# Attention with all keys resident: first loads in quarters, weights ahead of x, and the first block's scores with their shift rows last

### What does this kernel compute?

```python
# x: 1 x 1024 x 128, ctx_768: 1 x 6404 x 96, 8 heads of 64
x = x + L0_xattn(layernorm(x), ctx_768)
x = x + L0_ffn(layernorm(x))

def xattn(x, context):
    q, k, v = x @ Wq, context @ Wk, context @ Wv         # in 8 heads
    attn = softmax(einsum('bihd,bjhd->bhij', q, k) * SCALE)
    return einsum('bhij,bjhd->bihd', attn, v) @ Wo + bo

def ffn(x, ...):                                         # once per token
    ft = sigmoid(x @ wf.T + c0 @ uf.T + bf)
    it = sigmoid(x @ wi.T + c0 @ ui.T + bi)
    gt = tanh(x @ wc.T + c0 @ uc.T + bc)
    c = ft * c0 + it * gt
    return tanh(x @ wo.T + c @ uo.T + bo)
```

### Which lines change?

The first chunk of the context (8 tiles) comes in four transfers, by half of the partitions and half of the tiles, two from SyncE's queue and two from ScalarE's; TensorE waits for each half of the tiles. On SyncE's queue Wv and Wk now stand ahead of x. The high and low parts of Wv are made before those of Wk, and both before GpSimd works on x. `v_products` makes its two products with `ctx_hi` before it waits for `ctx_lo`. VectorE makes `context_low(0)` to `(2)` before or between the parts of the first layer norm, and comes to the second half of x after `context_low(4)`. In the first block both steps' score products are made as soon as each bank is free, and the `shift` rows are added to both last; the maxima of group 1 move between them.

```diff
 sync:
+            for n in range(2):
+                sp.dma_start(ctx_raw[0:DH, n * FIRST:(n + 1) * FIRST, :],
+                             keys[0:DH, n * FIRST:(n + 1) * FIRST, :]).then_inc(load_first[n], 16)
+            sp.dma_start(Wv_raw, Wv).then_inc(load_wv, 16)
+            sp.dma_start(Wk_raw, Wk).then_inc(load_wk, 16)
             sp.dma_start(x_raw[:, 0:QT, :], x[0].rearrange("(n p) d -> p n d", p=P)[:, 0:QT, :]).then_inc(load_x[0], 16)
-            sp.dma_start(Wk_raw, Wk).then_inc(load_wk, 16)
-            sp.dma_start(Wv_raw, Wv).then_inc(load_wv, 16)
             sp.dma_start(Wq_raw, Wq).then_inc(load_wq, 16)
...
 gpsimd:
+            pool.wait_ge(w_hi, 1)
+            pool.tensor_tensor(Wv_lo[:, :], Wv_raw, Wv_hi[:, :], ALU.subtract).then_inc(pool_w, 1)
+            pool.wait_ge(w_hi, 2)
+            pool.tensor_tensor(Wk_lo[:, :], Wk_raw, Wk_hi[:, :], ALU.subtract).then_inc(pool_w, 1)
             centre(0, ln_step)
             square(0, ln_step)
-            pool.wait_ge(w_hi, 1)
-            pool.tensor_tensor(Wk_lo[:, :], Wk_raw, Wk_hi[:, :], ALU.subtract).then_inc(pool_w, 1)
-            inverse_root(0, QT, ln_step, 0)
-            normalise(0, ln_step)
-            pool.wait_ge(w_hi, 2)
-            pool.tensor_tensor(Wv_lo[:, :], Wv_raw, Wv_hi[:, :], ALU.subtract).then_inc(pool_w, 1)
             pool.wait_ge(w_hi, 3)
             pool.tensor_tensor(WqD_lo[:, :, :, :], Wq_raw.rearrange("p (h a d) -> p h a d", h=HEADS, a=1)
                                .broadcast_to([P, HEADS, 2, DH]), WqD_hi[:, :, :, :], ALU.subtract).then_inc(pool_w, 1)
+            inverse_root(0, QT, ln_step, 0)
+            normalise(0, ln_step)
+            v_low(0)
             centre(1, ln_step2)
             square(1, ln_step2)
-            v_low(0)
...
 tensor, v_products:
-                taken("C", V_TILES[i][-1] // CT)
+                pe.wait_ge(ring_hi, high("C", V_TILES[i][-1] // CT))
                 for a, t in enumerate(V_TILES[i]):
-                    chi, clo = [c[0:DC, t * P:(t + 1) * P] for c in (ctx_hi, ctx_lo)]
+                    chi = ctx_hi[0:DC, t * P:(t + 1) * P]
                     pe.matmul(b[:, a, :], chi, Wv_hi[:, :], start=True, stop=False)
                     pe.matmul(b[:, a, :], chi, Wv_lo[:, :], start=False, stop=False)
+                taken("C", V_TILES[i][-1] // CT)
+                for a, t in enumerate(V_TILES[i]):
+                    clo = ctx_lo[0:DC, t * P:(t + 1) * P]
                     m = pe.matmul(b[:, a, :], clo, Wv_hi[:, :], start=False, stop=True)
...
 tensor, the first block (unshifted and shifted are the two halves of scores):
+            def first_scores():
+
+                assert [use(u[0], int(u[1:]))[0] for u in ("M23", "M24", "M25", "V23")] == list(range(DEPTH))
+                taken("M", 23)
+                unshifted(0)
+                taken("M", 24)
+                unshifted(1)
+                taken("M", 25)
+                taken("Q", 1)
+                max_pair(1, 0)
+                taken("V", 23)
+                minus_max_rows(0)
+                shifted(0)
+                shifted(1)
...
                 if block_n == 0:
-                    for what in RING[-DEPTH:]:
-                        taken(what[0], int(what[1:]))
-                    minus_max_rows(0)
-                if not final:
-                    max_pair(g + 1, 2 * b)
-                scores(2 * block_n)
-                scores(2 * block_n + 1)
+                    first_scores()
+                else:
+                    if not final:
+                        max_pair(g + 1, 2 * b)
+                    scores(2 * block_n)
+                    scores(2 * block_n + 1)
...
 scalar:
-            for g in range(FIRST_LOADS):
+            for n in range(2):
+                act.dma_start(ctx_raw[DH:P, n * FIRST:(n + 1) * FIRST, :],
+                              keys[DH:P, n * FIRST:(n + 1) * FIRST, :]).then_inc(load_first[n], 16)
+            for g in range(1, FIRST_LOADS):
                 act.dma_start(ctx_raw[:, g * CT:(g + 1) * CT, :],
                               keys[:, g * CT:(g + 1) * CT, :]).then_inc(load_ctx[g], 16)
...
-            act.wait_ge(load_wk, 16)
-            act.copy(Wk_hi[:, :], Wk_raw).then_inc(w_hi, 1)
-            context_high(0)
             act.wait_ge(load_wv, 16)
             act.copy(Wv_hi[:, :], Wv_raw).then_inc(w_hi, 1)
+            context_high(0)
+            act.wait_ge(load_wk, 16)
+            act.copy(Wk_hi[:, :], Wk_raw).then_inc(w_hi, 1)
             context_high(1)
...
 vector:
+            context_low(0)
             dve.wait_ge(load_x[0], 16)
             layer_norm_mean(x_raw, 0, QT, ln_step, 0)
+            context_low(1)
+            context_low(2)
             layer_norm_var(x_sq[:, 0:QT, :], 0, QT, ln_step, 0)
-            context_low(0)
-            context_low(1)
-            dve.wait_ge(load_x[1], 16)
-            layer_norm_mean(x_raw, QT, 2 * QT, ln_step2, 0)
-            context_low(2)
             first_keys_low(0)
             context_low(3)
             context_low(4)
+            dve.wait_ge(load_x[1], 16)
+            layer_norm_mean(x_raw, QT, 2 * QT, ln_step2, 0)
             x_low(0)
```

More of the change, by code:

```diff
@@ L48 @@
 FIRST_LOADS = 3
+FIRST = CT // 2
 LN_STEPS = 8
@@ L271, in build @@
         load_wv = sem("load_wv")
+        load_first = [sem(f"load_first{n}") for n in range(2)]
         load_ctx = [sem(f"load_ctx{n}") for n in range(GROUPS)]
@@ L534, in context_turned @@
                 b = turn("C", g)
-                pe.wait_ge(load_ctx[g], 16 if g < GROUPS - 1 else 48)
+                if g > 0:
+                    pe.wait_ge(load_ctx[g], 16 if g < GROUPS - 1 else 48)
                 for j in range(min(CT, TILES - g * CT)):
+                    if g == 0 and j % FIRST == 0:
+                        pe.wait_ge(load_first[j // FIRST], 32)
                     m = pe.transpose(b[0:DC, j // 4, (j % 4) * P:(j % 4 + 1) * P], ctx_raw[:, g * CT + j, :],
@@ L625, in first_keys @@
                 if n == 0:
-                    pe.wait_ge(pool_w, 1)
+                    pe.wait_ge(pool_w, 2)
                 for a, c in enumerate(range(2 * n, min(2 * n + 2, CHUNKS))):
@@ L641, in v_products @@
                 if i == 0:
-                    pe.wait_ge(pool_w, 2)
+                    pe.wait_ge(pool_w, 1)
+                pe.wait_ge(ring_hi, high("C", V_TILES[i][-1] // CT))
+                for a, t in enumerate(V_TILES[i]):
+                    chi = ctx_hi[0:DC, t * P:(t + 1) * P]
+                    pe.matmul(b[:, a, :], chi, Wv_hi[:, :], start=True, stop=False)
+                    pe.matmul(b[:, a, :], chi, Wv_lo[:, :], start=False, stop=False)
                 taken("C", V_TILES[i][-1] // CT)
                 for a, t in enumerate(V_TILES[i]):
-                    chi, clo = [c[0:DC, t * P:(t + 1) * P] for c in (ctx_hi, ctx_lo)]
-                    pe.matmul(b[:, a, :], chi, Wv_hi[:, :], start=True, stop=False)
-                    pe.matmul(b[:, a, :], chi, Wv_lo[:, :], start=False, stop=False)
+                    clo = ctx_lo[0:DC, t * P:(t + 1) * P]
                     m = pe.matmul(b[:, a, :], clo, Wv_hi[:, :], start=False, stop=True)
@@ L735, in scores @@
             def scores(step):
-                g = step // STEPS
                 if is_seeded(step):
@@ L744, in scores, with unshifted @@
                     pe.wait_ge(p_ready, step - 1)
+                unshifted(step)
+                shifted(step)
+            def unshifted(step):
                 product(step, 0, q_hi, True)
@@ L747, in scores, with shifted @@
                 product(step, 0, q_lo, False)
+            def shifted(step):
+                g = step // STEPS
                 if step % STEPS == 0:
@@ L1010, in v_high @@
                     act.copy(prob[:, s:s + 2, :], b[:, :, :]).then_inc(ring_free[use("V", i)[0]], 1)
+            act.wait_ge(load_wv, 16)
+            act.copy(Wv_hi[:, :], Wv_raw).then_inc(w_hi, 1)
+            context_high(0)
             act.wait_ge(load_wk, 16)
             act.copy(Wk_hi[:, :], Wk_raw).then_inc(w_hi, 1)
-            context_high(0)
-            act.wait_ge(load_wv, 16)
-            act.copy(Wv_hi[:, :], Wv_raw).then_inc(w_hi, 1)
             context_high(1)
```

### What does the profiler show before the change?

The page is one execution under the profiler, slowest core; times in us unless marked ns, Lnnn a source line. Parts: engine busy times, 40 slices in busy tenths (PEclk is TensorE's granted clock), DMA queues, the critical chain, the costliest instruction groups (busy, mean ns, idle before and its releaser), DMA issues.

```text
span 916.4 us, 31483 instructions
## 1 busy us (share of the span) xinstructions
PE 884.6 (97%) x14407; PEld 537.0 (59%) x14439; DVE 606.4 (66%) x652; ACT 708.1 (77%) x804; POOL 820.9 (90%) x465
## 2 busy tenths in 40 slices
PE   6998999999999999999999999999999999999996
PEld 4333665666666665656666566666566656666663
DVE  4975766676766767676766667676666767675534
ACT  5986878788777778787787778787787878787874
POOL 6697998999899998999999998999999988999793
PEclk8997999999999999999999999999999999999998
DMA  8000000000000000000000000000000000000000
GB/s 210 1 1 2 2 2 2 3 2 2 3 3 3 3 2 3 2 3 2 3 1 3 2 3 2 3 2 3 2 2 3 3 2 3 25 3 2 2 2 24
DMA packets 8028, 7.86 MB, mean 9 GB/s; under 512 B 1432, under 2 KB 6808, under 8 KB 7896
## 3 DMA queue, kind: packets, MB, share of 16 engines
q1 hardware_dynamic: 7464, 4.67, 2.0%
q10 hardware_dynamic: 432, 1.18, 0.4%
HBM read 5.33 MB, written 0.52 MB: 6 GB/s over the span
## 4 chain that ended last, share of the span: by engine, by line
PE 72%; POOL 17%; DVE 7%; ACT 3%; issue 1%; DMA 1%; DVEq 0%; ACTq 0%; POOLq 0%
PE sc L731 21%; POOL prob_lo L492 15%; PE accs L768 10%; PE mx L580 9%; PE accs L770 8%; PE accs L773 8%; PE sc L751 4%; DVE part_max L1279 4%; PE accs L564 2%; ACT prob L1076 2%; POOL V L445 1%; PE accs L566 1%; PE accs L568 1%; DVE o_norm L1381 1%; PE accs L807 1%
## 5 line engine op out<-in xcount | busy, mean ns | idle before, releaser
L492 POOL TENSOR_TENSOR prob_lo<-prob 128x1024 bf16<-128x1024 f32 (+1 forms) x411 | 754.1, 1865 | 63.6 <-ACT prob L1076 61.3
L1279 DVE TENSOR_REDUCE part_max<-mx 128x1 f32<-128x1024 f32 x368 | 450.0, 1223 | 225.9 <-PE mx L580 225.4
L1076 ACT ACTIVATE prob<-sc 128x1024 f32<-128x1024 f32 (+1 forms) x416 | 397.0, 1006 | 136.2 <-PE sc L751 136.1
L768 PE MATMUL accs<-V,prob 128*128 128x65 bf16 x3264 | 306.0, 193 | 7.3 <-POOL prob_lo L492 5.2
L770 PE MATMUL accs<-V,prob 128*128 128x64 bf16 x3264 | 304.1, 194 | 0.0
L768 PEld LDWEIGHTS accs<-V,prob 128*128 128x128 bf16 x3264 | 228.2, 98 | 62.4 <-issue 33.7
L731 PE MATMUL sc<-q_hi,K 64*128 64x512 bf16 (+1 forms) x1664 | 246.2, 375 | 0.0
L770 PEld LDWEIGHTS accs<-V,prob 128*128 128x128 bf16 x3264 | 232.2, 97 | 0.2
L773 PE MATMUL accs<-V,prob_lo 128*128 128x65 bf16 x3264 | 231.2, 193 | 0.0
L1094 ACT CAST sc<-shift 128x1024 f32<-128x1024 bf16 (+1 forms) x187 | 183.3, 980 | 5.9
L731 PE MATMUL sc<-q_lo,K 64*128 64x512 bf16 (+1 forms) x832 | 157.0, 374 | 0.0
(11 more groups left out here) (242 smaller groups left out, 518.8 us busy)
## 6 DMA issues: line engine op xcount, KB each, us to landing
V<-in_ctx_dram ACTq DMA_DIRECT2D x3, 384.0 KB, 6.2
V<-in_ctx_dram SPq DMA_DIRECT2D x3, 384.0 KB, 8.2
V<-in_x_dram SPq DMA_DIRECT2D x2, 256.0 KB, 7.3
K<-in_L_xattn_Wo_dram SPq DMA_DIRECT2D x2, 256.0 KB, 9.5
ctx_lo<-in_x_dram SPq DMA_DIRECT2D x1, 512.0 KB, 4.7
V<-in_L_xattn_Wq_dram SPq DMA_DIRECT2D x1, 256.0 KB, 7.5
out_dram<-xnT_lo SPq DMA_DIRECT2D x1, 256.0 KB, 2.4
out_dram<-V SPq DMA_DIRECT2D x2, 128.0 KB, 1.9
```

The costliest lines, as they stand in the source:

```text
L492: pool.tensor_tensor(prob_lo[:, s, :], prob[:, s, :], prob_hi[:, s, :], ALU.subtract).then_inc(lo_pool, 1)
L768: pe.matmul(acc4[:, qt, :], hi, V[:, off:off + DH + 1], start=t == 0 and qt == 0, stop=False, skip_group_check=True)
L1076: act.activation(p, sc[step % 2][:, :, 0:score_columns(step)], ACT.Exp, scale=SCALE).then_inc(p_ready, 1)
L1279: return dve.tensor_reduce(part_max[:, qts[0], piece:piece + 1], b[:, :, :], AX.XY, ALU.max)
```

### What were the times without the change?

| what | value |
|---|---|
| median of three runs | 914.69 us |
| profiled execution, its time and its span | 918.18 us, 916.4 us |
| TensorE (PE) busy | 884.6 us, 97% |
| GpSimd (POOL) busy | 820.9 us, 90% |
| ScalarE (ACT) busy | 708.1 us, 77% |
| VectorE (DVE) busy | 606.4 us, 66% |
| mean granted clock of TensorE | 0.987 |
| engines' chain that ended last | PE 72%, POOL 17%, DVE 7%, ACT 3% |

### What was predicted before the run?

TensorE, busy 97% of the span, paces the kernel from the first block on; about 2.3 us from the start and 3 us from the first block, together 5.3 off 914.7, give 909.4 us, range 905.5 to 913.2 us.

### What happened to the run time?

Faster: a run takes 0.58% less time than it did.

The changed kernel takes 910.1 us (median of six runs, 909.76 to 910.31); the kernel before took 914.6 us beside it (six runs, 913.53 to 916.54). The ratio is 0.9942, with a 95% interval of 0.9926 to 0.9959: 0.6% faster. Run again, beside the kernel before (median 915.92 us, 17 runs, 912.35 to 918.67), it took 910.03 us (six runs, 909.6 to 910.47), ratio 0.9933 (0.9917 to 0.9948). The changed kernel's times lie within 0.9 us of each other in either set; those of the kernel before spread over 3 to 6 us.

A forecast was written before the change was run, and what follows sets the result against it.

The forecast's parts named there:

- the start: Prologue: V products start 2 to 3 us sooner and the second layer norm lets GpSimd go sooner; about 2.3 us.
- the first block: First block: score products run under the last maxima, first products with V 2 to 4 us sooner; taken as 3 us.
- The V products start 2 to 3 us sooner: Prologue: with weights first and high products before the low context, TensorE's V products start 2 to 3 us sooner.
- VectorE loses its 3.51 us wait for the second half of x: Prologue: VectorE no longer waits 3.51 us for x's second half, behind which the third chunk's low part stood.
- The second mean takes back some 0.9 us: Prologue: the second mean, now inside VectorE's full stretch, takes some 0.9 us from the start's gain.
- In the first block the score products run under the last maxima: First block: products run under the last maxima's 1.24 us; 1.3 us less to the first exponential, 2 us to the second.
- something that might add to the gain: First block: products with V come 2 to 4 us sooner, the more if TensorE, idle for less time, keeps its clock.
- The way to a slower kernel: Late x holds the ring, start loses 2 us, clock falls later and cancels early scores: 916.5 us; slower chance 0.05.

The follow-up runs named there:

- the start alone: The changed kernel with the first block back in its old order, the start keeping the change: 910.59 us, ratio 0.9944.
- The kernel with the useless transposes: The kernel before with 18 thrown-away transposes while TensorE waits for the low part of Wv: 913.49 us, ratio 0.9965.

### Why was the prediction right, and which of its steps were not?

The forecast was 909.4 us, with a range of 905.5 to 913.2 us and 0.78 for faster; the kernel took 910.1 us. The total held partly by luck: the start was taken too small and the first block too large, and the mechanism behind much of the gain was not the one that was named.

**"The V products start 2 to 3 us sooner, worth 2.3 us at the moment from which GpSimd is busy to the end of the prologue."** The place was right: that moment, the second root of the layer norm, sets the end of the prologue 45.0 us later in every profiled execution, and it came 2.8 us sooner (27.25 us against 30.07), 3.8 us sooner in another execution (26.25). The step that failed is how. The products started 1.5 us sooner (11.63 against 13.14), less than forecast, and the stretch from there to the transposes behind the first keys took 3.85 us and not 5.37. That second 1.5 us is the clock: in the changed kernel only the first four products were 0.43 us apart, before all twelve. The forecast had no term for it at the start, though the trace of before had the products 0.43 us apart there. Nor is 2.3 us the sum of the terms that were named: 2 to 3 us less 0.9 us is 1.1 to 2.1 us. The term was too small as well: by medians the start alone gave 5.4 us, not 2.3.

**"VectorE loses its 3.51 us wait for the second half of x."** True, but it was mentioned as an extra, and it is part of a condition. The products that use the low context had to wait for VectorE whatever the weights did. The changed kernel with VectorE's order put back took 916.98 us, no faster than the kernel before (ratio 1.001, 0.9997 to 1.0022): TensorE stood 5.41 us ahead of the low products, and the root came at 33.41 us.

**"The second mean takes back some 0.9 us."** It is in the chain that ended last in the profiled execution after the change, as 0.60 us and 0.17 us of VectorE's work from 20.53 us on, and not in that of the kernel's other profiled execution. Its price was not tried by itself.

**"In the first block the score products run under the last maxima; 1.3 us less to the first exponential, 2 to 4 us less to the first product with V, 3 us in all."** From `neg_max` to the first exponential it took 3.20 us and now takes 1.84, 1.36 us less, and from `neg_max` to the first product with V 10.2 us and now 5.9, 4.3 us less. The sizes fit this pair of executions. But the new place of the products was not what won it. With the start changed, the old order kept, and the early products made and thrown away, the first exponential came 1.93 us after `neg_max` (2.28 us without the thrown-away products), the clock stayed at 1.00 there, and the kernel took 910.04 us, where the changed kernel took 910.03 us beside a kernel before of the same speed (915.95 and 915.92 us). What is won is the clock, because TensorE works where it had stood idle: from 75 to 86 us the clock was granted at 0.55 in the profiled execution of before (the row gives the busy times of the five engines, then the granted clock),

```profile
75.00:86.00 11.00, 9.27 (x66) 3.62 (x67) 4.48 (x5) 5.52 (x6) 6.42 (x4) 0.55 0.01 2
```

and at 1.00 after:

```profile
75.00:86.00 11.00, 10.12 (x154) 5.83 (x154) 7.20 (x7) 9.23 (x11) 10.80 (x6) 1.00 0.01 1
```

The forecast had named the clock here as something that might add to the gain. In time this term was too large: the 4.2 us of this pair are those of a long execution of before, and by medians the first block's order gave 2.1 us alone (915.95 to 913.83) and 0.56 us on top of the changed start (910.59 to 910.03), the latter within the spread. The two errors, in the start and in the first block, cancelled.

**The way to a slower kernel** that was named, x arriving late and holding the ring, did not make the kernel slower, but its first step did happen. x was now behind two weights and two more transfers, and the first mean moved from 5.49 to 10.27 us. Its transposes still came sooner than before (17.88 against 20.98 us), but TensorE now waited for x there, 0.45 us in one profiled execution and 1.20 us in the other, where it had not waited before. What this wait costs was not tried. Worked out from its own terms the case ends at 916.7 us (914.7 and 2), not at 916.5.

The Trainium skill bears on this: the page "TensorE: Matmul & The Clock Gate", section "Part 1: The HAM clock gate (the "warmup" mystery)", says that "the default state is throttled, and activity releases the throttle". The kernel with the useless transposes, its products at the same start and at twice the pace, agrees with it.

### What carries over to other kernels?

Where a fixed chain of engines follows a wait of TensorE, look at how far apart the products behind the wait start, and compare it with the same products later: here twelve of them at twice their distance cost 2.6 us, as much as the wait itself (2.56 us). To learn whether an idle stretch or an order is what costs, fill the stretch with work that is thrown away and leave the order; it takes a few lines. Here it gave 2.7 us of the root's moment with nothing moved ahead of the wait, and in the first block it gave the short way to the first exponential (1.93 us, against 1.84 with the products moved). A weight made sooner gives nothing until the last of the operands is sooner too: with VectorE's old order the high products started early and TensorE then stood 5.41 us for the low context.

### What did the runs show of the hardware that was not expected?

The row of the granted clock does not show the first stretch at half pace. In the changed kernel it reads 1.00 from 5 to 13 us:

```profile
5.00:13.00 8.00, 5.90 (x24) 4.42 (x25) 3.30 (x4) 5.08 (x6) 3.98 (x4) 1.00 1.04 336
```

yet eight transposes of a chunk take 1.94 us at 8.19 us and 1.08 us at 15.48 us, and the V products from 11.63 us on start 0.43 us apart. When the full pace began differed between executions of the same code: in the other profiled execution of the changed kernel the V products were 0.43 us apart once, from 11.26 us, and then 0.22, and its root came 1.0 us sooner. The page "TensorE: Matmul & The Clock Gate" of the Trainium skill, section "Seeing it yourself", warns that the recorded clock events are not always to be trusted; this trace agrees, so the distance between starts is the safer reading.

The time spread of a kernel was itself a sign of the clock. The kernel before varied by up to 6 us, and its times went with the mean granted clock of each run: of 41 runs, the nine at 0.987 took 917.8 to 918.7 us, and the three at 0.996 or more took 912.4 to 913.6 us. The changed start with the first block as before varied by 7 us, from 907.8 us at 1.000 to 914.87 us at 0.991; the changed kernel and the one with the thrown-away score products, which keep TensorE at work both at the start and under the last maxima, varied by 0.9 and 1.3 us. The recorded clock does not tell all. The kernel before at 0.996 or more is still 1.9 us or more slower than the changed kernel at 0.996 or 0.998 (909.6 to 910.5 us), and whether that is the sooner start or a half pace that the row does not show stays open.
